# Attention with a third score bank, an earlier join of x, and operands loaded in fewer, earlier transfers

### What does this kernel compute?

```python
q = (x @ Wq).reshape(b, n, 32, 16)              # x: layer norm of the stream
k, v = jnp.split(ctx @ Wkv, 2, axis=-1)         # ctx: 4 x 512 tokens of 256
q = apply_axial_rope(q, pos_map)
k = apply_axial_rope(k, ctx_pos_map)
logits = jnp.einsum('bqhd,bkhd->bhqk', q, k) * scale
w = jax.nn.softmax(logits, axis=-1)
attn = jnp.einsum('bhqk,bkhd->bqhd', w, v)
return attn.reshape(b, n, 512) @ Wout + bout
```

### Which lines change?

1. The groups' order is one list, `STEP`. The scores by key go through three PSUM banks instead of two; the bank of the turned maxima is now bank 0 of these, and the values are summed and turned back in one bank. Turning back and dividing come one step sooner (group g-1).
2. All gathers are joined to `x` before the first rotation; the normalised `x` is turned ahead of the second and third items.
3. ScalarE makes the second part of items 0 and 1 right behind the first part. Before, the second part of item 1 came after the normalisation of a batch of `x` and the first part of item 2.
4. The operands are loaded in 6 transfers per group instead of 12 (the DRAM layout has the three parts side by side); the loads of groups 1 to 3 stand together behind store 3.
5. The first two splits of the maxima move from VectorE to GpSimd.
6. The weights of the last stage are loaded after the first four steps instead of ahead of them.

```diff
-Q_PART = (0, 0, 1, 1, 0, 2)
-K_PART = (0, 1, 0, 1, 2, 0)
+Q_PART = (0, 1, 0, 1, 2, 0)
+K_PART = (0, 1, 2, 0, 0, 1)
+Q_RUNS = ((0, 0, 2), (2, 0, 3), (5, 0, 1))
+K_RUNS = ((0, 0, 3), (3, 0, 1), (4, 0, 2))
...
-    ORDER = ("qkqkvkk", "qkqkvkk", "qkqkkvk", "kqqkkvk")
+    STEP = "q k0 k1 k2 v v k2 q m0 k1 q k2 k0 k1 q k2 v k1 q k0 q k1 k2 v c q k0 k1 k2 n q".split()
+    KEYS = [int(s[1]) for s in STEP if s[0] == "k"]
...
-        ppv, pmi = pvm[:, 0], pvm[:, 1]
-        pmt = pmi.bitcast(BF16)[:, 0:P]
+        ppv = pvm[:, 0]
+        key_bank = (pst[:, 0], pst[:, 1], pvm[:, 1])
+        pmt = key_bank[0].bitcast(BF16)[:, 0:P]
+        pmt_early = psc[0][:, 0].bitcast(BF16)[:, 0:P]
...
-                for j, (qp, kp) in enumerate(zip(Q_PART, K_PART)):
-                    rows = slice(j * HD, (j + 1) * HD)
-                    for m, (dst, part) in enumerate(((qs, qp), (ks, kp))):
-                        src = qk_dram[m, part, bass.ds(i + r // RG, 1)].rearrange("o d h t -> (o d) h t")
-                        sp.dma_start(dst[rows, r % RG], src[:, r % RG * G4:(r % RG + 1) * G4]).then_inc(s_ld[r % RG], 16)
+                for m, (dst, runs) in enumerate(((qs, Q_RUNS), (ks, K_RUNS))):
+                    for at, part, count in runs:
+                        src = qk_dram[m, bass.ds(i + r // RG, 1), part:part + count]\
+                            .rearrange("o a d h t -> (o a d) h t")
+                        sp.dma_start(dst[at * HD:(at + count) * HD, r % RG], src[:, r % RG * G4:(r % RG + 1) * G4])\
+                            .then_inc(s_ld[r % RG], 16)
...
             load_qk(0, 0)
-            load_qk(0, 1)
             store(2)
             store(3)
-            load_qk(0, 2)
+            for r in range(1, RG):
+                load_qk(0, r)
...
             std(2)
-            for n in range(ITEMS + 1):
-                if n == 2:
-                    std(3)
-                    act.preload_act_table_set("natural_log_exp_and_others")
-                    normalise(2)
-                if n == 5:
+            normalise(2)
+            std(3)
+            act.preload_act_table_set("natural_log_exp_and_others")
+            for n in range(ITEMS - 1):
+                if n == 1:
                     normalise(3)
                 if n in (FIRST + 5, FIRST + 9):
-                    copy_max(0, (n - FIRST - 5) // G4)
-                if n < ITEMS:
-                    part_1(n)
-                if n >= 1:
+                    copy_max(0, (n - FIRST - 5) // G4, pmt_early)
+                part_1(n)
+                if n < 2:
+                    part_2(n)
+                if n > 2:
                     part_2(n - 1)
...
             inverse(2)
+            for t in range(13, NT):
+                combine(t)
+            variance(3)
             rotate(0)
-            combine(13)
-            rotate(1)
-            combine(14)
-            combine(15)
-            variance(3)
             inverse(3)
-            for n in range(2, ITEMS):
+            for n in range(1, ITEMS):
...
                 if kt == 0:
                     pe.wait_ge(s_lv[ring_at], (i + r // RG) * 16 + 16)
                     pe.wait_ge(s_e, g * 16 + 16)
                     if after(i, r, 1):
-                        pe.wait_ge(s_pc, g)
+                        pe.wait_ge(s_a, g)
```

More of the change, by code:

```diff
@@ L1286, in attention @@
         s_n = sem("minus_max_parts")
+        s_sp = sem("first_maxima_steps")
         s_mt = sem("maxima_transposed")
@@ L1301, in pair_bank, with last_in_bank @@
             return pvm if n % 2 else pst
+        def last_in_bank(j):
+            at = [n for n in range(16) if KEYS[n] == KEYS[j]]
+            return at[at.index(j) - 1]
+        turn_at = STEP.index("m0")
+        after_turn = [n for n in range(16) if KEYS[n] == 0 and
+                      [x for x, s in enumerate(STEP) if s[0] == "k"][n] > turn_at][0]
         def no(i, r):
@@ L1308, in after, with run @@
             return not isinstance(i, int) or no(i, r) >= k
-        def run(eng, step):
+        def run(eng, step, once=None):
             for r in range(RG):
                 step(0, r)
+            if once:
+                once()
             with eng.Fori(1, NG // RG - 1) as i:
@@ L1328, in store @@
                 for c in range(2):
-                    dst = qk_dram[n % 2, :, n // 2, c * HALF:(c + 1) * HALF].rearrange("a d h t -> (d h) a t")
+                    dst = qk_dram[n % 2, n // 2, :, c * HALF:(c + 1) * HALF].rearrange("a d h t -> (d h) a t")
                     sp.dma_start(dst, parts[n % RP][:, c]).then_inc(s_ps[n % RP], 16)
@@ L1359, in step @@
             def step(i, r):
+                if not after(i, r, 1):
+                    return
                 if inside(i, r + 3):
@@ L1363, in step @@
                     load_v(i, r + 1)
-                    if after(i, r, 1):
-                        maxima(i, r + 1)
+                    maxima(i, r + 1)
             for b in range(B):
@@ L1389, in _ @@
             load_v(0, 0)
+            load_v(0, 1)
             for n in range(FIRST + 5, ITEMS - 2):
@@ L1394, in _, with last_weights @@
                 store(n)
[L1395 to L1399, removed]
+            def last_weights():
+                for r in range(RP):
+                    sp.wait_ge(s_ps[r], 32 * ITEMS // RP)
+                sp.dma_start(w1[:], a["w1T"].rearrange("(k p) e -> p k e", p=P)).then_inc(s_last, 16)
+                sp.dma_start(bo[:], a["bo"].partition_broadcast(P)).then_inc(s_bo, 16)
+            run(sp, step, last_weights)
             sp.wait_ge(s_t, 16 * (NG - 2))
@@ L1413, in _, with rest_1, part_3, split @@
                         .then_inc(s_gat[t % GR], 16)
-            for n in range(ITEMS + 1):
-                if n < ITEMS:
[L1416 to L1419, removed]
-                if n >= 1:
[L1421 to L1424, removed]
+            def rest_1(n):
+                pool.wait_ge(s_p1, n + 1)
+                if n >= 2:
+                    pool.wait_ge(s_p3, n - 1)
+                pool.tensor_tensor(r1[n % 2], qr[:, n % 2], parts[n % RP][:, :, 0], ALU.subtract).then_inc(s_r1, 1)
+            def part_3(n):
+                pool.wait_ge(s_p2, n + 1)
+                pool.tensor_tensor(parts[n % RP][:, :, 2], r1[n % 2], parts[n % RP][:, :, 1], ALU.subtract)\
+                    .then_inc(s_p3, 1)
+            def split(g):
+                pool.wait_ge(s_mx, g * 8 + 8)
+                pool.tensor_scalar(mr[:, g], mx[:, g], -1.0, None, ALU.mult).then_inc(s_sp, 1)
+                pool.wait_ge(s_sp, g * 4 + 1)
+                pool.wait_ge(s_zero, 1)
+                pool.tensor_copy(m3[:, g, 0], mr[:, g]).then_inc(s_sp, 1)
+                pool.wait_ge(s_sp, g * 4 + 2)
+                pool.tensor_tensor(mr[:, g], mr[:, g], m3[:, g, 0], ALU.subtract).then_inc(s_sp, 1)
+                pool.wait_ge(s_sp, g * 4 + 3)
+                pool.tensor_copy(m3[:, g, 1], mr[:, g]).then_inc(s_sp, 1)
+                pool.wait_ge(s_sp, g * 4 + 4)
+                pool.tensor_tensor(m3[:, g, 2], mr[:, g], m3[:, g, 1], ALU.subtract).then_inc(s_n, 4)
+            for n in range(2):
+                rest_1(n)
+                part_3(n)
+            rest_1(2)
+            for n in range(3, ITEMS):
+                if n in (FIRST + 4, FIRST + 8):
+                    split((n - FIRST - 4) // G4)
+                rest_1(n)
+                part_3(n - 1)
+            part_3(ITEMS - 1)
             pool.wait_ge(s_bo, 16)
@@ L1471, in part_2, with last_parts, copy_max @@
                 act.activation(parts[n % RP][:, :, 1], r1[n % 2], ACT.Copy).then_inc(s_p2, 1)
-            def copy_max(i, r):
+            def last_parts(done):
+                if done == 2:
+                    part_2(ITEMS - 2)
+                if done == 4:
+                    part_1(ITEMS - 1)
+                if done == 8:
+                    part_2(ITEMS - 1)
+            def copy_max(i, r, bank=pmt):
                 g = no(i, r)
@@ L1477, in copy_max, with exps @@
                     act.wait_ge(s_md, 16 * (g - 1))
-                act.activation(mT[:, r % 2], pmt[0:3 * G4 * TB], ACT.Copy).then_inc(s_mc, 1)
-            def exps(i, r, h):
+                act.activation(mT[:, r % 2], bank[0:3 * G4 * TB], ACT.Copy).then_inc(s_mc, 1)
+            def exps(i, r, j):
                 g = no(i, r)
[L1482 to L1486, removed]
+                act.wait_ge(s_t, g * 16 + (j + 1))
+                if j == 0 and after(i, r, 2):
+                    act.wait_ge(s_pv, g - 1)
+                act.activation(pr[r % 2][:, j // TB, j % TB], key_bank[KEYS[j]], ACT.Exp).then_inc(s_e, 1)
             def copy_values(i, r):
@@ L1495, in step @@
             def step(i, r):
-                for h in range(G4):
-                    exps(i, r, h)
-                    if h == 0 and after(i, r, 1) and inside(i, r + 1):
+                j = 0
+                for what in STEP:
+                    if what[0] == "k":
+                        exps(i, r, j)
```

(114 more changed lines are left out.)

### What did one profiled run look like?

The page is one execution under the profiler, slowest core; times in us unless marked ns, Lnnn a source line. Parts: engine busy times, 40 slices in busy tenths (PEclk is TensorE's granted clock), DMA queues, the critical chain, the costliest instruction groups (busy, mean ns, idle before and its releaser), DMA issues. The chain is left out here.

```text
span 1759.7 us, 22630 instructions
## 1 busy us (share of the span) xinstructions
PE 1540.0 (88%) x6580; PEld 669.6 (38%) x6581; DVE 1177.1 (67%) x1726; ACT 1006.3 (57%) x1551; POOL 518.1 (29%) x314
## 2 busy tenths in 40 slices
PE   5688878879857999999998789589999999898997
PEld 1334334334432444444443333123333333244543
DVE  7688988989885222222225749568888888369875
ACT  3798988979933001111113332357777777678775
POOL 1478678678860710000005446340000000000000
PEclk7698988979978999999999889689999999999999
DMA  5101102002472545458526453543332333020000
GB/s 176 42 31 46 51 19 67 18 13 72 137 255 94 191 62 190 150 177 274 177 85 200 130 126 112 199 79 79 74 84 71 83 74 81 29 96 1 31 30 36
DMA packets 105352, 173.47 MB, mean 99 GB/s; under 512 B 18323, under 2 KB 52499, under 8 KB 104259
## 3 DMA queue, kind: packets, MB, share of 16 engines
q1 hardware_dynamic: 83750, 124.62, 24.4%
q0 software_dynamic: 6624, 23.14, 4.4%
q10 hardware_dynamic: 14912, 24.89, 4.2%
HBM read 109.29 MB, written 54.92 MB: 93 GB/s over the span
## 5 line engine op out<-in xcount | busy, mean ns | idle before, releaser
L1582 DVE TENSOR_REDUCE a_mx<-a_s 128x2 f32<-128x1024 f32 x256 | 301.1, 1218 | 58.5 <-PE a_s L1704 57.0
L255 POOL TENSOR_TENSOR m_hs<-m_hs,m_C 128x1024 f32<-128x1024 f32 x128 | 301.3, 2367 | 117.0 <-DVE m_hs L447 116.4
L447 DVE TENSOR_TENSOR_SCAN m_hs<-m_dA,m_d 128x512 f32<-128x512 f32 x256 | 296.9, 1205 | 53.6 <-PE m_d L584 32.9
L859 ACT ACTIVATE e_sg<-e_gu 128x256 f32<-128x256 f32 x63 | 24.2, 383 | 312.8 <-PE e_gu L1091 312.8
L584 PE MATMUL m_d<-ident_sb,m_dBuT 128*128 128x128 f32 x1024 | 169.4, 300 | 27.4 <-ACT m_dBuT L332 14.4
L584 PEld LDWEIGHTS m_d<-ident_sb,m_dBuT 128*128 128x128 f32 x1024 | 122.4, 151 | 176.3 <-DVE m_hs L447 104.9
L1724 PE MATMUL a_t<-ring_sb 99*128 99x512 bf16 x512 | 181.1, 393 | 7.2 <-ACT early_sb L1486 3.8
L1486 ACT ACTIVATE a_pr<-a_t 128x512 f32<-128x512 f32 x256 | 142.3, 596 | 63.1 <-PE a_t L1724 61.9
L353 ACT ACTIVATE m_dA<-m_dt,m_negA 128x512 f32<-128x512 f32 x256 | 170.4, 712 | 7.7 <-DVE m_hs L447 7.6
L1704 PE MATMUL a_s<-ring_sb 96*128 96x512 bf16 x512 | 152.8, 390 | 24.3 <-DMA ring_sb<-qk_dram 14.1
L1486 ACT ACTIVATE early_sb<-a_t 128x512 f32<-128x512 f32 x256 | 142.2, 596 | 51.6 <-PE a_t L1724 50.6
(11 more groups left out here) (308 smaller groups left out, 2386.3 us busy)
## 6 DMA issues: line engine op xcount, KB each, us to landing
ring_sb<-qk_dram SPq DMA_DIRECT2D x384, 64.0 KB, 2.8
e_w<-in_ex_gu SPq DMA_DIRECT2D x16, 1024.0 KB, 6.7
xg_dram<-zeros_sb SPq DMA_DIRECT2D x2, 6016.0 KB, 28.5
e_xg<-xg_dram ACTq DMA_DIRECT2D x47, 256.0 KB, 2.7
yg_dram<-e_yo ACTq DMA_DIRECT2D x47, 256.0 KB, 2.0
m_C<-c_dram SPq DMA_DIRECT2D x64, 128.0 KB, 2.9
m_dt<-m_dt SPq DMA_DIRECT2D x64, 128.0 KB, 2.4
e_w<-in_ex_dn SPq DMA_DIRECT2D x16, 512.0 KB, 8.3
```

The source lines that it names most:

```text
L255: pool.tensor_tensor(hs[:, J % RH], hs[:, J % RH], C2[:, N % RC].unsqueeze(1).broadcast_to([P, 2, L]), ALU.mult).then_inc(s_hc, 1)
L447: dve.tensor_tensor_scan(hs[:, J % RH, h], dA[:, j % RA], pd[j % RD][:], 0.0, ALU.mult, ALU.add)\
L1582: dve.tensor_reduce(mx[:, r % 2, h * TB + 2 * c:h * TB + 2 * c + 2], psc[c][:], AX.X, ALU.max)\
```

### What were the times without the change?

| | |
|---|---|
| median of 3 runs | 1756.34 us (1755.08 to 1762.23) |
| profiled execution | 1761.8 us, span 1759.7 us |
| TensorE busy | 1540.0 us (88%) |
| VectorE busy | 1177.1 us (67%) |
| ScalarE busy | 1006.3 us (57%) |
| GpSimd busy | 518.1 us (29%) |
| mean DMA rate | 99 GB/s |

### Faster or slower?

New time over old: 0.9712, so faster.

The changed kernel took 1706.78 us (median of 4 runs, 1703.17 to 1707.53) beside 1756.83 us for the kernel before on the same chip: ratio 0.9712, 95% interval 0.9693 to 0.9731, or 50 us less. The forecast was 1731 us with a range of 1708 to 1750 us.

What follows compares the result with a forecast made beforehand. The prediction took TensorE to set the pace in the groups, VectorE next. From 1756 us it took 14 us for the groups and 11 us for the load wait ahead of them: 1731 us, range 1708 to 1750 us.

Steps and rivals of the forecast that it cites:

- the step that put the 14.1 us of load wait on the first scores: Ahead of the groups: first scores by query waited 14.1 us for operands, held by items 0 and 1's second parts; 11 us back.
- off the path: Last stage's later weights, and the split on GpSimd: claimed to lie off the path, worth 0 us.
- three more joins ahead of the first rotation: Ahead of the groups: the first rotation stands behind three more joins, counted against the gain, without a size of its own.
- 11 us for all of this: Ahead of the groups: most of the 14.1 us load wait comes back, 11 us.
- 0.65 us of room per group: Steady groups: TensorE stands still some 0.65 us of 12.15 us; 0.4 to 0.5 us won, 14 us over 32 groups.
- 0.5 us for the transposes: Steady group: TensorE's transposes take about 0.5 us by estimate, added to 11.0 us of matmuls to make 11.5 us.
- VectorE does keep some: Steady groups: VectorE, then above 90% busy with its division in a closely packed step, keeps some of the 0.65 us.
- the ring of waits: Groups, way to lose: the packed step makes new waits, 0.8 us more per group, 1771 us; chance of slower 0.07.
- the chain from division to turned maxima: Groups, slower case: values wait for the division, the division for copy and turn, the turned maxima for bank 0.

### Why was the prediction right and wrong?

The direction was right, the size was half of what came: 25 us forecast, 50 us measured (1756.83 to 1706.78 us).

**What failed: the step that put the 14.1 us of load wait on the first scores.** The forecast read "14.1 us behind the operand load" in a row that sums all scores by query from 980 to 1160 us, took it for the first scores' wait, hung it on the second parts of items 0 and 1, and called the later weights "off the path", 0 us. The timeline of the kernel before shows the first scores with no wait at all at 1039.22 us, and 14.09 us in one piece at 1149.15 us, for the operands of group 3. These had been issued at 1129.90 us, 1 us behind the 4 MB of the last stage's weights, and the loads there landed after 13.4 us (median) instead of 2.8 us. With the second parts made at once alone, the kernel took 1759.66 us beside 1757.46 us: nothing. With the weights put back in front of the loads in the changed kernel, it took 1725.66 us, 18.9 us more, and the stall was back with 21.07 us. So the place of a transfer that the forecast counted as free was the largest single piece that was isolated. The 14.1 us did go, as the forecast wanted, but by the part that it had put at 0; so far that step came out by luck.

**What was counted as a cost and was a gain: `x` joined and turned sooner.** The forecast set three more joins ahead of the first rotation against the gain. In the trace the first rotation does start later, at 991.77 instead of 988.30 us. But TensorE had waited for the normalised `x` ahead of items 3 and 5, 8.84 us and 6.52 us, with VectorE behind it. The first of these waits was only exchanged: VectorE now waits 12.14 us ahead of item 2, and item 4 rotates at 1022.74 instead of 1023.68 us. The gain comes between items 4 and 5, where the wait is gone: item 5 rotates at 1027.47 instead of 1042.48 us, and the last item at 1098.36 instead of 1113.73 us. Alone on the kernel before this gave 7.8 us (1749.65 us), and the first scores then did wait for their operands, 8.63 us.

**The parts hang together.** On the kernel before, the last stage's weights loaded later gave 8.1 us alone, `x` joined and turned sooner 7.8 us, the second parts at once nothing; all together with the 6 larger transfers, and the groups as before, they gave 22.2 us (1734.97 us). The forecast had 11 us for all of this. The second parts and fewer transfers were the right remedy for a wait that only appears when `x` comes sooner: with all together the first scores wait for no load.

**The groups: right mechanism, term mis-sized.** The forecast had TensorE pacing the groups with 0.65 us of room per group, 0.4 to 0.5 us of it won, 14 us in all. Its 0.5 us for the transposes, an estimate, is what the trace gives (four hold TensorE 0.44 us, from 1305.94 to 1306.38 us, and the fifth 0.06 us). The steady group went from 12.29 to 11.75 us, 0.54 us, some 17 us over 31 groups. The weight loads of the scores by key waited 104 us for exponents in 260 us before and 43 us in 236 us after; in their place those of the scores by query now wait 32.6 us for VectorE's row maxima (1.9 us before), so VectorE does keep some, as forecast. What was missing is the first group: between two kernels with the same changes ahead of the groups, it took 30.8 us from the first scores by key to the first copy of the values in the old order, and 24.4 us in the new one. In the old order TensorE's granted clock was 0.50 to 0.51, its lower level of 1.2 GHz, from 1100 to 1120 us, in the new one only from 1104 to 1110 us; how much of the 6.4 us is the clock's and how much the order's was not separated. The third bank has little part in it, as with two banks in the new order the first copy came 26.0 us behind the first scores by key. The changed kernel is 28.2 us faster than the one with the old groups and all else changed (1734.97 us). Within these 28.2 us, and not run alone, are the split of the first two groups on GpSimd and the last two items' parts, which ScalarE makes between the first exponents; the split comes ahead of the first scores by key, and up to these the two kernels are 1.3 us apart.

**The other side: the ring of waits.** The forecast's way to lose was a packed step that waits for its own banks. The three banks avoid it; with two banks in the new order the kernel took 1786.2 us and a group 14.3 us. The condition named for it was the chain from division to turned maxima. What it hangs on is the number of banks: in 240 us TensorE's scores by key waited 20.8 us for exponents and 6.2 us for the turned maxima to be copied out of their bank, where in the kernel before they waited 0.8 us in 260 us.

**The main cause of the 50 us:** two halves that the runs part. The order of the groups in three banks, with the two small pieces that go with it, gives 28.2 us (1734.97 to 1706.78 us), of which 17 us are steady groups and 6.4 us the first group. What the change does ahead of the groups and to the transfers gives 22.2 us (1757.15 to 1734.97 us). Within that second half the largest place is one in a queue: with the weights in front again the changed kernel loses 18.9 us, while their move alone on the kernel before gave 8.1 us: there the wait came back at a later group, which took 20.8 instead of 12.24 us, and the stall to be saved was 14.09 us and not 21.07 us.

### What carries over to other kernels?

A wait in a row that sums a stretch has no date: look up in the timeline which instruction waited before naming what it waited for, and look at what was issued on the same queue just ahead of it. A large transfer for a later stage belongs behind the loads that the next steps need, and wherever it is put, what is issued behind it waits about its whole length (13.4 us behind 12.8 us here); count that wait at the new place as well: in the changed kernel the two groups behind the weights take 15.5 and 13.0 us instead of 11.75 us. Where several waits lie one behind the other, a remedy for the second can be worth nothing alone and something once the first is gone (here the parts together gave 22.2 us, one by one 16 us), so price such parts together.

### What did the runs show of the hardware?

A load of 64 KB on the queue of the 4 MB transfer landed after 13.4 us, against 2.8 us over the span, and making the loads fewer and larger did not change it: with the weights first in the changed kernel they landed after 14.2 us. The wait is longer than the weights alone: in the kernel before these had landed by about 1141.7 us, 12.8 us behind their issue, and the scores started at 1149.15 us. Between 1129.00 and 1141.70 us the core moved 344 GB/s, and in the 7.5 us behind that, with the bias, the operands and the values left, 171 GB/s.

While the groups start, TensorE also runs at a lower clock for a time. In the kernel before TensorE was busy 11.52 of the 20 us from 1098 to 1118 us, and its granted clock was 0.50 to 0.53, the lower level of 1.2 GHz, from 1119 to 1154 us, through the stall and 5 us behind it. The windows of the changed kernel from its first scores by key on:

```profile
1099.00:1110.00 11.00, 7.70 (x21) 2.54 (x19) 8.25 (x10) 9.45 (x15) 8.58 (x5) 0.69 0.23 74
1110.00:1124.00 14.00, 13.19 (x73) 3.93 (x72) 12.30 (x15) 11.07 (x22) 1.93 (x1) 1.00 0.64 181
```

Here the clock is back at 1.00, 2.4 GHz, from 1110 us on. At the lower level a matmul of the scores holds TensorE 0.43 us (two from 1107.18 to 1108.03 us), at the higher one 0.22 us (two from 1117.57 to 1118.00 us). With the groups in their old order and the rest as in the changed kernel, the lower level lasted longer:

```profile
1104.00:1120.00 16.00, 15.21 (x36) 4.19 (x40) 10.29 (x12) 9.42 (x17) 2.52 (x2) 0.50 0.41 132
```

The Trainium skill (TensorE: Matmul & The Clock Gate, "What's actually happening") gives 1.2 GHz for an engine that was idle and 2.4 GHz for one that was busy. The traces agree in the 14 us of standstill, at 0.50, and in the steady groups, at 1.00. They differ from it where the groups start: there the clock was 0.50 with TensorE busy 13.75 of 16 us (1119 to 1135 us of the kernel before) and 15.21 of 16 us (1104 to 1120 us, groups in the old order), and the measurement decides.
